# Decoder layer on one core: row maxima over 13 units of an attention step, auxiliary rows ahead of the last exp units, output projection inside the fourth step

## What was changed

Row maxima: the twelve groups of a step's maxima, before at units 4 to 11 with two in each of the first four, go one to a unit at units 0 to 4 and 6 to 12. Projections: k moves from units 2 and 3 to units 3 and 4, v from units 5 and 7 to unit 8 and behind the last unit (units 6 and 8 in the first step of a batch, 13 and behind the last in the fourth). Auxiliary rows: their transposes and ScalarE's copy go from behind the last exp unit to ahead of unit 14, and the order in ring C with them. The weighted sum of the third key block goes from behind the units to unit 13. Output projection: from units 10 to 13 to units 5, 7, 9 and 11 of the fourth step, ahead of v in ring A. On VectorE the moments go to unit 13 of the fourth step, and the swaps, rotations and low parts to the units that follow the new projections. On GpSimd the residual's bias is added in halves in the second and third steps, and the roots of the variances are taken ahead of the last diagonal.

```diff
--- before.py
+++ after.py
@@ -261,7 +261,7 @@
 
 
         A_FIRST = "xxxxqkvvqk" + "qkv"
-        A_STEPS = "qkv" + "xxxx" + "qkv" + "qkv" + "qkv" + "oooo"
+        A_STEPS = "qkv" + "xxxx" + "qkv" + "qkv" + "qk" + "oooo" + "v"
         A_LAST = "qkv" + "p" * ((E + 1) * KT) + "oooo"
 
         def copied_by_act(uses):
@@ -273,13 +273,13 @@
         A_AT = {1: 0, 2: TT + 3, 3: TT + 6, 4: TT + 9}
 
         def at_qkv(g, c):
-            return A_AT[g] + c
+            return A_BATCH - 1 if g == G and c == 2 else A_AT[g] + c
 
         def at_x(tt):
             return 3 + tt
 
         def at_out(b, tt):
-            return (3 + (E + 1) * KT if isinstance(b, int) and b == NB - 1 else A_BATCH - TT) + tt
+            return (3 + (E + 1) * KT if isinstance(b, int) and b == NB - 1 else A_BATCH - 1 - TT) + tt
 
         def at_prep(n):
             return 3 + n
@@ -314,10 +314,11 @@
             return b * (G // 2) + g // 2
 
         def nC_aux(s):
-            return s * (1 + J)
+            return 0 if isinstance(s, int) and s == 0 else (s - 1) * (1 + J) + 1 + AUX_UNIT
 
         def nC_score(s, j):
-            return s * (1 + J) + 1 + j
+            last = isinstance(s, int) and s == STEPS - 1
+            return s * (1 + J) + 1 + j + (1 if j >= AUX_UNIT and not last else 0)
 
         def nC_odd(n, s, g, *j):
 
@@ -339,9 +340,14 @@
 
 
 
-        PROJECT_UNIT = {0: (0, 0), 1: (0, 1), 2: (1, 0), 3: (1, 1), 5: (2, 0), 7: (2, 1)}
-        MAX_UNIT = (4, 4, 5, 5, 6, 6, 7, 7, 8, 9, 10, 11)
-        FILL_UNIT = 10
+        Q_AND_K = {0: (0, 0), 1: (0, 1), 3: (1, 0), 4: (1, 1)}
+        PROJECT_UNIT = {0: Q_AND_K | {8: (2, 0), J: (2, 1)}, 1: Q_AND_K | {6: (2, 0), 8: (2, 1)},
+                        2: Q_AND_K | {8: (2, 0), J: (2, 1)}, 3: Q_AND_K | {8: (2, 0), J: (2, 1)},
+                        4: {0: (0, 0), 1: (0, 1), 2: (1, 0), 3: (1, 1), 13: (2, 0), J: (2, 1)}}
+        MAX_UNIT = (0, 1, 2, 3, 4, 6, 7, 8, 9, 10, 11, 12)
+        X_UNIT = {10: 0, 11: 1, 12: 2, 13: 3}
+        OUT_UNIT = {5: 0, 7: 1, 9: 2, 11: 3}
+        AUX_UNIT = 14
         SWAP = list(range(HD // 2, HD)) + list(range(HD // 2))
 
         def max_units(u):
@@ -454,7 +460,8 @@
                     acts, dves = copied_by_act(older), len(older) - copied_by_act(older)
                     both = False
                 elif i < 2:
-                    acts, dves = ACT_LOOP + ACT_BATCH * b - 1 + i, DVE_LOOP + DVE_BATCH * b - 1 + i
+
+                    acts, dves = ACT_LOOP + ACT_BATCH * b - 1 + i, DVE_LOOP + DVE_BATCH * b
                     both = True
                 else:
                     older = (A_LAST if isinstance(b, int) and b == NB - 1 else A_STEPS)[:i - 1]
@@ -578,31 +585,31 @@
 
                 s = step(b, g)
                 more = STEPS if not isinstance(s, int) else STEPS - 1 - s
-                for u in range(J):
-                    if more >= 2 and u in PROJECT_UNIT:
-                        c, half = PROJECT_UNIT[u]
+                for u in range(J + 1):
+                    if more >= 2 and u in PROJECT_UNIT[g]:
+                        c, half = PROJECT_UNIT[g][u]
                         if g == 2 and u == 0:
                             pe.wait_ge(a_read, DVE_LOOP + DVE_BATCH * b + TT)
                         if c < 2:
                             project((g + 2) % G, c, step_qkv(b, g, c), half)
                         else:
                             project_v((g + 2) % G, step_qkv(b, g, c), half)
+                    if u == J:
+                        break
                     for n in prep_unit(s, u):
                         matrix_transposes(n)
+                    if u == AUX_UNIT and more >= 1:
+                        aux_transposes(s + 1, g + 1)
                     score_exp(s, g, u)
                     if more >= 1:
                         for m in max_units(u):
                             score_max(b, g + 1, m)
-                    if FILL_UNIT <= u < FILL_UNIT + TT:
-                        if g == 1 and more >= G:
-                            x_transposes(b + 1, u - FILL_UNIT, (b, at_x(u - FILL_UNIT)))
-                        if g == G:
-                            out_project(b, u - FILL_UNIT)
-                    if u in (5, 9):
+                    if g == 1 and more >= G and u in X_UNIT:
+                        x_transposes(b + 1, X_UNIT[u], (b, at_x(X_UNIT[u])))
+                    if g == G and u in OUT_UNIT:
+                        out_project(b, OUT_UNIT[u])
+                    if u in (5, 9, 13):
                         weighted(s, g, (u - 5) // 4)
-                if more >= 1:
-                    aux_transposes(s + 1, g + 1)
-                weighted(s, g, 2)
                 weighted(s, g, 3)
 
             pe.wait_ge(const_loaded, 16)
@@ -794,22 +801,20 @@
                 for u in range(J):
                     for n in prep_unit(s, u):
                         matrix_hi(n)
+                    if u == AUX_UNIT and more >= 1:
+                        aux_rows(s + 1, g + 1)
                     exp_scores(s, g, u)
                     if u == 1 and not (isinstance(s, int) and s == 0):
                         attn_round(s - 1, g - 1)
                     if more >= 2:
-                        if u in (2, 4):
-                            projected(g + 2, u // 2 - 1, step_qkv(b, g, u // 2 - 1))
-                        if u == 6:
-                            stack_hi(s + 2, g, 0)
-                        if u == 8:
+                        if u in (2, 5):
+                            projected(g + 2, u // 5, step_qkv(b, g, u // 5))
+                        if u in (7, 11):
+                            stack_hi(s + 2, g, u // 11)
+                        if u == (9 if g == 1 else J - 1):
                             projected_v(g + 2, step_qkv(b, g, 2))
-                        if u == 9:
-                            stack_hi(s + 2, g, 1)
-                    if g == 1 and more >= G and FILL_UNIT <= u < FILL_UNIT + TT:
-                        x_hi(b + 1, u - FILL_UNIT, (b, at_x(u - FILL_UNIT)))
-                if more >= 1:
-                    aux_rows(s + 1, g + 1)
+                    if g == 1 and more >= G and u in X_UNIT:
+                        x_hi(b + 1, X_UNIT[u], (b, at_x(X_UNIT[u])))
 
             def w_part_hi(g, c):
                 if c == (2 if g == 1 else 0):
@@ -928,13 +933,16 @@
                                         rows[:, tt, :], None, bounds_check=SLOTS * P - 1,
                                         oob_is_err=False).then_inc(scattered, 16)
 
-            def rows_out(b):
+            def roots(b):
 
                 pool.tensor_copy(pos_now[:], pos[:, bass.ds(b * TT, TT)]).then_inc(pos_ready, 1)
                 hold(pool, pool_passed, ln_step, LN1_OPS * b + LN1_OPS)
                 pool.tensor_scalar(var1[:], mv1[:, :, 1], EPS, None, ALU.add).then_inc(ln_var, 1)
                 pool.wait_ge(ln_var, b + 1)
                 pool.tensor_tensor(rstd1[:], var1[:], halves[:], ALU.pow).then_inc(ln_rstd, 1)
+
+            def rows_out(b):
+
                 hold(pool, pool_passed, pos_ready, b + 1)
                 for tt in range(TT):
                     row_out(b, tt)
@@ -952,10 +960,10 @@
                         row_out(b, tt - 1)
                 row_out(b, TT - 1)
 
-            def residual(b):
-                pool.wait_ge(res_loaded, 16 * b + 16)
-                for tt in range(TT):
-                    pool.tensor_tensor(rows[:, tt, 0:D], rows[:, tt, 0:D], bo[:], ALU.add).then_inc(res_ready, 1)
+            def residual(b, tt):
+                if tt == 0:
+                    pool.wait_ge(res_loaded, 16 * b + 16)
+                pool.tensor_tensor(rows[:, tt, 0:D], rows[:, tt, 0:D], bo[:], ALU.add).then_inc(res_ready, 1)
 
             def run_step(b, g):
                 s = step(b, g)
@@ -965,10 +973,14 @@
                     turned(s + 2, g, 0)
                     turned(s + 2, g, 1)
                 diagonal(s, 1)
+                if g in (2, 3):
+                    residual(b, 2 * g - 4)
                 diagonal(s, 2)
+                if g == G:
+                    roots(b)
                 diagonal(s, 3)
-                if g == 2:
-                    residual(b)
+                if g in (2, 3):
+                    residual(b, 2 * g - 3)
                 if g == G:
                     rows_out(b)
 
@@ -1122,28 +1134,28 @@
                         normalize(s - 1)
                     if u == 2 and not (isinstance(s, int) and s == 0):
                         attn_rest(s - 1, g - 1)
-                    if more >= 2 and u in (3, 4):
+                    if more >= 2 and u in (3, 6):
                         n_act = 6 if g == 0 else ACT_LOOP + ACT_BATCH * b + 3 * (g - 1)
-                        swapped(n_act + u - 3, g, u - 3)
+                        swapped(n_act + u // 6, g, u // 6)
                     for n in prep_unit(s, u):
                         matrix_lo(n)
                     if more >= 1:
```

(20 more changed lines are left out.)

## The computation

```python
qkv = x @ w_qkv + b_qkv
q = q * cos + rotate_half(q) * sin
k = k * cos + rotate_half(k) * sin
logits = einsum('bhqd,bhkd->bhqk', q, k) / sqrt(hd)      # causal mask
attn = einsum('bhqk,bhkd->bhqd', softmax(logits), v)
x = layernorm(x + attn @ w_o + b_o)
# per token, one of 4 experts chosen by its id; silu(x W) * (x W), then W again
x = layernorm(x + expert_layer(x, token_ids, ctx))
# relu up/down projection plus a gated common expert
x = layernorm(x + relu(x @ W_up.T) @ W_down.T + sum(softmax(top2(x @ W_gate.T))) * (x @ W_expert))
```

## The kernel as it stood

| | before |
|---|---|
| median of 3 runs | 844.69 us (844.14 to 844.76) |
| the profiled execution, own time | 845.55 us |
| its span | 843.8 us |
| TensorE matmul busy | 730.4 us (87%) |
| TensorE weight load busy | 562.5 us (67%) |
| VectorE busy | 524.3 us (62%) |
| ScalarE busy | 306.5 us (36%) |
| GpSimd busy | 223.5 us (26%) |
| chain that ended last | PE 74%, DVE 12%, issue 5%, ACT 4%, DMA 3% |

### Its profile

The page is one execution under the profiler, slowest core; times in us unless marked ns, Lnnn a source line. Parts: engine busy times, 40 slices in busy tenths (PEclk is TensorE's granted clock), DMA queues, the critical chain, the costliest instruction groups (busy, mean ns, idle before and its releaser), DMA issues.

```text
span 843.8 us, 14605 instructions
## 1 busy us (share of the span) xinstructions
PE 730.4 (87%) x4404; PEld 562.5 (67%) x4405; DVE 524.3 (62%) x1349; ACT 306.5 (36%) x599; POOL 223.5 (26%) x280
## 2 busy tenths in 40 slices
PE   4768989898888997988997783799999999999994
PEld 3635666566655675666664462588888888888884
DVE  3767855676766657566777553366666666666663
ACT  3324445433544425445246622122222222222221
POOL 0503223334153323352151313011111111121111
PEclk9959999999999999899999996799999999999998
DMA  8349633214142331532144512001001011011010
GB/s 246 102 103 267 165 83 95 58 41 127 47 153 51 74 89 50 162 75 66 37 149 107 218 51 75 12 24 32 29 25 37 25 37 37 25 37 37 25 38 3
DMA packets 44408, 65.73 MB, mean 78 GB/s; under 512 B 14280, under 2 KB 16328, under 8 KB 44369
## 3 DMA queue, kind: packets, MB, share of 16 engines
q1 hardware_dynamic: 39840, 56.87, 24.2%
q0 software_dynamic: 2800, 8.43, 2.7%
q10 hardware_dynamic: 1728, 0.01, 0.1%
HBM read 26.43 MB, written 14.46 MB: 48 GB/s over the span
## 4 chain that ended last, share of the span: by engine, by line
PE 74%; DVE 12%; issue 5%; ACT 4%; DMA 3%; SPq 1%; POOL 1%; DVEq 0%; POOLq 0%; ACTq 0%
PE A L443 11%; PE A L444 10%; PE A L445 10%; PE B L512 6%; PE num L547 5%; PE B L661 4%; PE den L547 4%; PE C L534 3%; DVE B L1051 3%; PE num L443 2%; PE num L445 2%; PE num L444 2%; PE C L445 2%; PE C L443 2%; PE C L444 2%
## 5 line engine op out<-in xcount | busy, mean ns | idle before, releaser
L443 PE MATMUL A<-arena 128*128 128x512 f32 (+2 forms) x472 | 178.9, 379 | 7.2 <-DVE arena L1277 2.9
L444 PE MATMUL A<-arena 128*128 128x512 f32 (+2 forms) x472 | 174.7, 370 | 0.0
L445 PE MATMUL A<-arena 128*128 128x512 f32 (+2 forms) x472 | 173.9, 368 | 0.0
L1051 DVE CUSTOM_DVE_ANT_0 B<-B,cst 128x128 f32<-128x128 f32 (+3 forms) x256 | 120.7, 511 | 20.5 <-PE B L512 20.1
L443 PEld LDWEIGHTS A<-arena 128*128 128x128 f32 x472 | 91.7, 194 | 24.8 <-issue 5.0
L512 PE MATMUL B<-arena 96*128 96x256 f32 (+2 forms) x256 | 76.7, 371 | 33.4 <-DVE mx L1051 32.6
L1277 DVE TENSOR_TENSOR arena<-B,arena 128x512 fp32r<-128x512 f32 x77 | 53.0, 688 | 80.0 <-ACT arena L865 80.0
L445 PEld LDWEIGHTS A<-arena 128*128 128x128 f32 x472 | 91.5, 194 | 15.1
L444 PEld LDWEIGHTS A<-arena 128*128 128x128 f32 x472 | 91.8, 195 | 13.5
L534 PE MATMUL C<-arena 128*128 128x256 f32 (+2 forms) x256 | 88.2, 363 | 5.0 <-ACT probsA L779 3.9
L916 POOL TENSOR_TENSOR rope<-rope,cst 128x512 f32<-128x512 f32 x64 | 81.8, 1307 | 26.2 <-DVE rope L1030 26.2
(11 more groups left out here) (153 smaller groups left out, 1310.8 us busy)
## 6 DMA issues: line engine op xcount, KB each, us to landing
arena<-rope SPq DMA_DIRECT2D x384, 64.0 KB, 2.0
probsB<-sorted_rows SPq DMA_DIRECT2D x20, 256.5 KB, 2.7
sorted_rows<-ybuf SPq DMA_DIRECT2D x20, 256.0 KB, 4.2
x_in<-in_x_dram SPq DMA_DIRECT2D x4, 1024.0 KB, 6.7
rows<-in_x_dram SPq DMA_DIRECT2D x4, 1024.0 KB, 7.1
x_in<-in_ctx_dram SPq DMA_DIRECT2D x2, 1024.0 KB, 7.8
rope<-in_ctx_dram SPq DMA_DIRECT2D x2, 1024.0 KB, 8.8
probsA<-in_L_attn_w_qkv_dram SPq DMA_DIRECT2D x2, 768.0 KB, 8.0
```

What stands on the lines that cost most here:

```text
L443: pe.matmul(o, l_hi, r_hi, start=first, stop=False)
L444: pe.matmul(o, l_hi, r_lo, start=False, stop=False)
L445: return pe.matmul(o, l_lo, r_hi, start=False, stop=last)
L1051: a = dve.tensor_tensor_reduce(scores, scores, mask[:, S - w:S], 1.0, -3.0e38, ALU.add, ALU.max, mx[:, qt, h:h + 1])
```

## A guess before measuring

TensorE, in turns with VectorE, was taken to bound the attention steps; 15 x (1.5 - 1.2) = 4.5 us plus about 12 us at the fourth and first steps, about 16 us off, gave 828 us, range 812 to 843.

## Measured

New time over old: 1.0225, so slower.

| | before | after |
|---|---|---|
| median | 844.73 us (844.14 to 845.8, 4 runs) | 863.74 us (862.42 to 865.67, 4 runs) |
| ratio to before | 1 | 1.0225, 95% interval 1.0201 to 1.0249 |
| span of the profiled execution | 843.8 us | 861.2 us |
| mean granted clock of TensorE, share of full | 0.953 | 0.933 |

The changed kernel is 2.25% slower; 828 us had been forecast.

What follows compares the result with a forecast made beforehand.

Steps and rivals of the forecast that it cites:

- The copy's new place costs 1.2 us a step, 18 us in all: End of each attention step: the auxiliary copy ahead of the last two exp units was charged 1.2 us in 15 steps.
- scenario for a slower kernel: Attention steps: full 1.86 us copy stall, first maxima 1 us late for stack transfers; 853 us, slower given 0.13.
- Spreading the maxima takes away 1.5 us in each of 15 steps: Attention steps: one group of maxima per unit removes most of TensorE's 23.5 us wait for B banks, 1.5 us a step.
- The fourth and the first step of a batch give 12 us more: Spreading the output projection and earlier moments save 1 to 2 us per fourth step, as much behind; about 3 x 4 us.
- The rival of late maxima: Step ends: VectorE's chain of maxima sets the time, the copy's wait stands in; above 855 us with auxiliary rows back.

## Review

### Why the prediction was wrong

The forecast was 828 us, 16 us faster: 22.5 us for the spread of the maxima and 12 us for the fourth and first steps of the batches, less 18 us for the new place of the auxiliary copy. Measured were 863.7 us, 19 us slower.

**The main cause of the slowdown is the place of the auxiliary copy.** In the changed kernel ScalarE copies the turned maxima (1.86 us) ahead of the last two exp units, and the last exp matmul needs the PSUM bank that the copy reads. TensorE waits 1.83 us for it, 14 times, 25.5 us in all. With the auxiliary transposes and the copy put back behind the exps, and all else left as changed, the kernel took 845.1 us instead of 863.7 (18.7 us less), a ratio of 1.0011 (0.9992 to 1.003) to the kernel before: the whole of the loss goes. Moved alone, in the kernel before, they cost 38 us (882.8 us, ratio 1.0456). With only half of each copy, in its changed place, the wait was 13.5 us and the time 848.4 us, so what is paid for is the copy's length, in its new place. The order of engines is what makes it costly: before, TensorE had the weighted sums and the next projections to do during the copy; in the changed kernel only one exp matmul lies between.

The Trainium skill, in PSUM — Partial Sum Buffer, section Engine vs sequencer instructions, says that ScalarE, VectorE and GpSimd take their queues strictly in order. The trace agrees: the exp of unit 14 starts at 169.77 us, when the copy that began at 167.89 has ended, though its scores were ready by about 168.0.

**"The copy's new place costs 1.2 us a step, 18 us in all": near in one comparison, half the price in the other, so the agreement is luck.** Undoing it in the changed kernel gave 18.7 us; doing it alone, in the kernel before, cost 38.2 us. Put the other way round, all the other parts together are worth 19.0 us while the copy stands ahead of the exps (882.8 to 863.7 us) and nothing while it stands behind them (844.6 to 845.1). The price was also made otherwise than argued: each step waited the full 1.83 us, and five of the steps waited about 1.2 us more at the last weighted sum. When the copy went back, 25.0 us of waits for it went, but other waits came in their place, so that all waits of the attention stage fell by only 10.8 us (59.8 to 49.0), and TensorE's busy time fell by 12.1 us (738.1 to 726.0). The forecast had the full stall only in its scenario for a slower kernel (1.86 us for the copy and 1 us for the stack DMAs in each step), and the 853 us of that scenario were still 11 short.

**"Spreading the maxima takes away 1.5 us in each of 15 steps": this is the step that failed.** In the changed kernel the waits for a B bank did fall, from 23.5 to 3.8 us, but not the time. With the spread alone, in the kernel before, the time was 843.4 us, ratio 0.9977 (0.9964 to 0.999), 1.3 us of gain where 22.5 were in the sum. The waits for a B bank went down by 10.3 us (23.5 to 13.2) and came back by 5.5 us at the auxiliary transposes (9.0 + 2.2 us to 13.9 + 2.8), since the last group now ends a unit later and the negation with it; the first step of the first batch waited 5.2 us for the DMAs that stack its rows, which it had not done before; TensorE's busy time rose by 4.5 us (730.4 to 734.9) at a mean granted clock of 0.937 instead of 0.953. A wait in the middle of a step is slack if a later wait of the same step has another source, and here the second and third steps of a batch end on the negation of VectorE's last maximum.

**"The fourth and the first step of a batch give 12 us more": borne out, but hidden in the changed kernel.** From auxiliary transposes to auxiliary transposes a fourth step and the first step behind it took 62.1 us before (162.31 to 224.43) and 60.7 us in the changed kernel (167.20 to 227.89), where two stalls of 1.83 us for the copy are in them. With the copy put back the pair took 57.6 us (161.93 to 219.54); over the three batches the pairs gave 4.5, 4.8 and 2.6 us, 11.8 us in all. With the copy moved alone the first pair took 66.4 us (169.60 to 236.03), 5.7 more than in the changed kernel, so the gain shows there too. The spread alone gave these pairs 0.8 us. Which of the moved projections, sums and moments brought the rest was not tried one by one.

**Two side effects were in no term of the sum.** The first: k's projection a unit later makes its swap two units later, GpSimd takes the rotation's products ahead of the next diagonal, and the second weighted sum waits 1.86 us for it, six times; the second steps took 28.9 us instead of 25.3 in the first batch, the third 27.4 instead of 25.9, the copy's stall included. The second: the bias sum, split and put ahead of the third diagonal. With the auxiliary rows put back it held GpSimd 5.46 us for a load and TensorE 3.65 us behind it. The same happened one batch later (5.72 and 3.92 us), and these two second steps took 30.3 and 30.1 us where that of the first batch, without such a wait, took 23.9. In the first of them TensorE was also busy 2.2 us longer, at a granted clock of 0.91 instead of 1.00. That makes about 12 us by this reading, an estimate, as no run has the bias sum alone in its old place. In the changed kernel itself GpSimd waited only 2.35 and 2.55 us for this load and TensorE not at all for what stood behind it, so the bias sum is no part of the 19 us; it is one reason why the copy put back gave no more than 18.7 us.

**The rival of late maxima is refuted as the cause of the loss, and half right as the fate of the gain.** The rival says that VectorE's chain of maxima ends a step, and that the wait for the copy only stands in for it. If that chain alone had set the end of a step, putting the auxiliary rows back would have left the time above 855 us; it was 845.1. The negated maxima then came in time (0.3 us of wait), and the first maxima of the steps waited 9.3 us in all for the DMAs that stack their rows, as the forecast's scenario for a slower kernel had said. That wait is absent while the copy's stall stands (no such row in the changed kernel): the stall hid it. Nor does the spread make it by itself: with the spread alone it came only in the first batch's first step, so other parts of the change have a share in it, presumably the later rotations, which was not tried. This is where the gain went with the auxiliary rows back: 23.5 us at the maxima before, against 6.4 for VectorE and 9.3 for DMAs, with 25.5 us for GpSimd's diagonals (15.5 + 10.0) where there had been 0.2. The waits within the attention stage add up to 50.5 us before, 59.8 us in the changed kernel and 49.0 us with the copy put back, leaving out in all three the first matmul behind the steps and all that follows.

**Clock.** The forecast had no term for it. Mean granted clock 0.953 before, 0.933 after, and TensorE busy 7.7 us more for the same matmuls; with the auxiliary rows moved alone 0.930 and 15.7 us more. The two do not go together one to one: with the auxiliary rows put back the mean clock was 0.945, still below 0.953, and TensorE was busy 4.4 us less than before. In the changed kernel the last 3.8 us before the transposes at 139.8 us ran at a granted 0.50, the 1.2 GHz level; TensorE had waited 1.83 us at 113.55, 1.17 us at 115.30 and 1.86 us at 133.15 in that step. The four auxiliary transposes took 0.65 us at 2.4 GHz and 1.12 us at 139.83.

The Trainium skill, in TensorE: Matmul & The Clock Gate, section A second HAM failure mode: psum-queue depth-cycling, tells of a kernel whose short idle spells between matmul groups made the clock go back and forth between its two levels. The trace fits it: no wait inside these steps is longer than 1.9 us, and the granted clock still falls. How much of the 19 us would remain at an unchanged clock was not measured apart.

**What stays open**: why k's projection put back made the changed kernel 6 us slower although the six waits of 1.86 us went, while with the copy put back too it took 3.7 us off; how much the moved output projection is worth by itself; and whether the bias sum in its old place, with the copy put back, gives the 12 us estimated above.

### What to carry to other kernels

A copy that releases a PSUM bank belongs behind the work that other engines wait for, or where the engine that needs the bank has at least the copy's length of other work in its own order; here 1.86 us with one short matmul in between cost 25.5 us of waits. Before a wait is counted as a gain, ask what the step would wait for next: spreading the maxima took 10.3 of 23.5 us of waits out of the middle of the steps and gave 1.3 us, as the ends of half of the steps hung on the same engine's last result and the first earlier start ran into the transfers that feed it. Where two parts of a change share a step, one comparison does not price either: the copy's place cost 38 us in one kernel and 19 in the other, and the gain in the fourth and first steps lay hidden behind the copy's stalls. Moves that look free, an operation one unit later on an engine far from busy, shift what stands behind it in its queue, and each such queue wants its own line in the sum.

### What the runs showed of the hardware that had not been expected

One more wait per step, of 2.0 us at most, in otherwise unchanged steps cost more than the waits: 25.8 us of waits for the copy (21.4 us more in sum), but 38 us of time, with 15.7 us more of busy time on the same 4404 matmuls at a mean granted clock of 0.930 against 0.953. Spreading the maxima lowered the mean granted clock too, to 0.937, although TensorE's waits in the attention stage became shorter in sum, 43.2 us against 50.5, or 48.4 with the 5.2 us in the first step. The longest of these waits were longer, though: 2.8 us with the maxima spread and 2.0 us before, from 100 us to the end of the steps. Whether that is the reason was not tried.
